# A convolution's 18 taps placed in one piece instead of spread over a query chunk, in a fused convolution, attention and expert kernel

## The chip, the cores and the metric

The kernel runs on one core of a Trainium2 chip. Its time is the device time of one execution in microseconds (us). Five engines work side by side and meet only at semaphores: TensorE (PE, with its weight loads as PEld), VectorE (DVE), ScalarE (ACT), GpSimd (POOL) and SyncE (SP), which issues the transfers. Each takes its own instructions strictly in the order in which they are written.

## The reference

Four images of 64 x 64 positions and 128 channels go through two layers.

Layer 0, the one that the change touches:

```python
c1 = conv_same(jax.nn.elu(x), W1, b1)         # 3x3, 128 -> 128 channels
c2 = conv_same(c1, W2, b2)                    # 3x3, 128 -> 256 channels
a, b = jnp.split(c2, 2, axis=-1)
c3 = a * jax.nn.sigmoid(b)
f = c3.reshape(B, N, C)                       # N = 4096 positions
q = f @ Wq + bq; k = f @ Wk + bk; v = f @ Wv + bv     # 4, 4 and 16 wide
dot = jnp.einsum('bnd,bmd->bnm', q, k) / scale
mask = jnp.tril(jnp.ones((N, N), jnp.float32), -1)    # strictly causal
dot = dot - (1.0 - mask) * 10000000000.0
dot = dot - jnp.max(dot, axis=-1, keepdims=True)
e = jnp.exp(dot) * mask
atten = jnp.einsum('bnm,bmd->bnd', e / (e.sum(-1) + 1e-10), v)
x = x + c3 + tile(atten, 8) @ W3 + b3
```

Layer 1 normalises, runs a 4-head attention over all 4096 positions (heads of 32), projects, and then a layer of 8 experts of which each position takes two. It makes up most of the time and is not changed.

## The kernel before

The 4096 positions are cut into J = 8 chunks of 512 (four tiles of 128). The four images ("batches") run one after the other in a hardware loop, the same instructions each time.

Each batch goes through: the first convolution; the **joint stage**; the preparation of layer 1 (`to_channels`, keys, queries, values); layer 1's attention; the experts. The joint stage holds the second convolution, layer 0's projections and its causal attention together. It is a loop over **query chunks** j = 0..7 (called row j here). In row j the attention of query chunk j is finished over the key blocks d = 0..j, while work for later rows is mixed in. TensorE's order is written out by hand:

- `scores0(nj, i)` (L1206): two matmuls, one pair of key tiles against a query chunk, into two PSUM banks; one exponential of ScalarE (L618) follows each pair. In step (j, d) the two pairs of the *next* step are issued.
- `values0(j, d)` (L1219): four matmuls on exponentials that were taken earlier.
- **Max tiles** (`max_tile`, L1184) of row j + 2: the causal softmax needs each query's maximum ahead of the exponentials, so 4(j + 3) tiles of scores are made, 16, 20, 24, 28 and 32 of them in rows 1 to 5, and VectorE reduces each one (L792; L797 for the four tiles on the diagonal, 128, 256, 384 and 512 wide). They go through two PSUM banks in turn: tile k waits (`s_mu`) until tile k - 2 is reduced.
- **Taps** (`conv2`, L1158) of convolution chunk j + 3, rows 0 to 4 only: 18 accumulating matmuls of 128x512, nine for the gate half and nine for the other. After the ninth, ScalarE takes the tanh (L594); after the eighteenth, VectorE's `gated` (L757, L759) makes c3, which `project0(j + 3)` (L1142 to L1145) reads at the end of row j.
- `finish0`, `shift_row` (L1230, L1195) early in row j, and `to_tokens0` (L1240) at its end.

Every step (j, d) has three places p = 0, 1, 2: after its first score pair, after its second, and after the values. `fill0` deals the taps and the max tiles out over these places; `taps_and_maxima` merges what falls on one place. From the same tables come the places of the other engines' parts: `TANH_AFTER` (behind which exponential the tanh stands on ScalarE) and `GATED_AFTER` (behind which max tile `gated` stands on VectorE). The wait of a chunk's first tap (`s_qk0s`, L1153 ff.) is for VectorE's `split0` (L766) of the chunk before.

In each row VectorE does, in this order: `divide0(j - 1)` (L815 to L819), `keep_shift` (L810), the max tiles with `gated` among them, `split0(j + 3)` and `residual0(j - 1)`.

Of the kernel before, what the change touches and what calls it, by code (L numbers as in the profile page):

```python
# [107 lines left out]
def shares(total, points):  # L108

    done = [round(total * k / points) for k in range(points + 1)]  # L110
    return [(done[k], done[k + 1]) for k in range(points)]


def fill0():

    taps, tiles = {}, {}
    for j in range(J):
        points = [(j, d, p) for d in range(j + 1) for p in range(3)]
        ahead = points[:max(1, round(0.8 * len(points)))]
        for point, cut in zip(ahead, shares(2 * TAPS2 if j + AHEAD < J else 0, len(ahead))):  # L120
            taps[point] = cut
        allowed = points[1:-1] if j else points
        for point, cut in zip(allowed, shares(CT * (j + 3) if j + 2 < J else 0, len(allowed))):
            tiles[point] = cut
    return taps, tiles


TAPS0, MAXIMA0 = fill0()


# [1383 lines left out]
```

## Time and profile before

| | |
|---|---|
| time, median of 3 runs | 4768.68 us (4767.32 to 4778.63) |
| the profiled execution's own time | 4776.55 us |
| its span, first to last instruction | 4774.8 us |
| TensorE busy | 91% of the span |
| VectorE busy | 69% |
| ScalarE busy | 57% |
| mean granted TensorE clock | 0.952 of full speed |
| rows 1 to 5 of the joint stage, first batch | 209.76 to 384.25 us |

The page counts matmuls in records; a tap (full f32) is two records, a max tile or a score matmul one. The ends of matmul records are modelled, so the distance between starts tells more than a record's length. "idle before <- X" is idle time of an engine ended by X. PEld is the same queue as PE: a wait before a weight load is a wait of TensorE's instruction stream, though earlier matmuls may still be running.

### The profile page before, as it was taken

What the parts mean: (1) busy time and instruction counts of PE and PEld (TensorE: products, weight loads), DVE (VectorE), ACT (ScalarE), POOL (GpSimd) and SP (SyncE); (2) the same over time, 40 slices, a digit from 0 to 9 for tenths busy, and PEclk for the clock granted to TensorE, in tenths of its full rate; (3) what the DMA queues carried; (4) which work ended last, traced back from release to release, by engine and by line L of the source; (5) the groups of instructions that cost most, each with busy time, mean ns of one, the idle gap of its engine ahead of it and who ended that gap; (6) DMA issues with size and microseconds to landing.
All of it is one profiled execution on the core that took longest, in us unless ns stands there. A gap on an engine that the chain in (4) does not pass through costs nothing.

```text
span 4774.8 us, 64582 instructions
## 1 busy us (share of the span) xinstructions
PE 4322.5 (91%) x20768; PEld 1922.2 (40%) x20768; DVE 3291.2 (69%) x3874; ACT 2701.1 (57%) x3296; POOL 599.0 (13%) x367
## 2 busy tenths in 40 slices
PE   6997999997899799999789979999978997999997
PEld 3443433334344333333434433333343443333334
DVE  1355889996236589999613658999861465899986
ACT  1124788883113488888311338888831134888873
POOL 1002011012100200100310020011030002001103
PEclk9999999997999999999799999999979998999997
DMA  1002000001000200000100020000010002000000
GB/s 48 0 1 45 22 14 14 8 8 44 7 1 1 57 16 9 14 8 8 46 5 1 1 60 14 8 14 8 7 49 3 1 1 60 14 8 14 13 3 18
DMA packets 75799, 80.60 MB, mean 17 GB/s; under 512 B 12688, under 2 KB 56880, under 8 KB 75440
## 3 DMA queue, kind: packets, MB, share of 16 engines
q1 hardware_dynamic: 75440, 76.07, 6.7%
q8 instruction: 194, 3.18, 0.3%
q14 instruction: 165, 1.35, 0.1%
HBM read 17.30 MB, written 8.39 MB: 5 GB/s over the span
## 4 chain that ended last, share of the span: by engine, by line
PE 85%; DVE 7%; issue 3%; SPq 3%; ACT 1%; POOL 0%; DMA 0%; DVEq 0%; ACTq 0%; POOLq 0%
PE ps L1352 24%; PE ps L1362 21%; PE ps L1158 11%; PE ps L1126 6%; PE ps L1484 5%; PE ps L1372 3%; PE ps L1219 3%; PE ps L1184 3%; PE ps L1206 2%; SPq L440 2%; DVE mx L792 1%; DVE work L871 1%; PE ps L1461 1%; PE ps L1302 1%; PE ps L1142 1%
## 5 line engine op out<-in xcount | busy, mean ns | idle before, releaser
L680 ACT ACTIVATE prob<-ps 128x1024 f32<-128x1024 f32 x2048 | 1986.1, 1024 | 405.7 <-PE ps L1352 405.7
L982 DVE TENSOR_TENSOR psums<-psums,prob 128x2048 f32<-128x2048 f32 x704 | 1633.0, 2320 | 44.8 <-ACT prob L680 28.0
L1352 PE MATMUL ps<-qst,kst 97*128 97x512 f32 x4096 | 1234.8, 424 | 22.8 <-DMA qst<-hi 22.8
L1362 PE MATMUL ps<-prob,v 128*32 128x512 f32 x8192 | 1086.0, 604 | 11.7 <-issue 7.7
L1352 PEld LDWEIGHTS ps<-qst,kst 97*128 97x128 f32 x4096 | 696.2, 189 | 964.4 <-ACT prob L680 802.7
L618 ACT ACTIVATE prob<-ps 128x1024 f32<-128x1024 f32 x288 | 289.0, 1024 | 506.1 <-PE ps L1206 505.3
L1158 PE MATMUL ps<-c,w 128*128 128x512 f32 x1152 | 560.5, 606 | 5.0 <-DVE k L766 5.0
L978 DVE TENSOR_TENSOR psums<-prob 128x2048 f32<-128x2048 f32 x160 | 404.0, 2525 | 206.0 <-ACT prob L680 206.0
L792 DVE TENSOR_REDUCE mx<-ps 128x1 f32<-128x512 f32 x448 | 302.5, 690 | 164.7 <-PE ps L1184 162.6
L1184 PE MATMUL ps<-k,q 128*128 128x512 f32 (+2 forms) x576 | 344.0, 613 | 31.7 <-DVE mx L792 20.1
L1362 PEld LDWEIGHTS ps<-prob,v 128*32 128x32 f32 x8192 | 165.2, 108 | 409.1 <-issue 370.9
L1158 PEld LDWEIGHTS ps<-c,w 128*128 128x128 f32 x1152 | 216.6, 193 | 205.6 <-issue 191.1
L1126 PE MATMUL ps<-c,w 128*128 128x512 f32 x576 | 264.7, 617 | 33.8 <-DVE c L751 33.8
L527 POOL TENSOR_TENSOR work<-work 128x512 f32<-128x512 f32 x28 | 89.7, 3204 | 1610.7 <-DVE work L934 1610.7
L505 POOL TENSOR_SCALAR_AFFINE_SELECT prob<-prob 128x128 f32<-128x128 f32 (+3 forms) x128 | 55.1, 455 | 1483.2 <-ACT prob L618 1483.2
L1484 PE MATMUL ps<-ew,xhT 128*128 128x512 f32 x512 | 228.3, 599 | 0.0
L708 ACT ACTIVATE prob<-ps,psums 128x128 f32<-128x128 f32 x512 | 146.4, 369 | 114.7 <-PE ps L1484 114.7
L1206 PE MATMUL ps<-q,k 128*128 128x512 f32 x576 | 193.6, 427 | 11.1 <-ACT prob L618 11.1
L1302 PE MATMUL ps<-con,work 128*128 128x128 f32 x256 | 60.8, 385 | 141.8 <-DVE work L871 141.8
L1184 PEld LDWEIGHTS ps<-k,q 128*128 128x128 f32 x576 | 107.1, 189 | 189.9 <-DVE mx L792 100.8
L1126 PEld LDWEIGHTS ps<-c,w 128*128 128x128 f32 x576 | 111.1, 196 | 173.9 <-issue 141.6
L574 ACT ACTIVATE c<-ps,b 128x512 f32<-128x512 f32 x32 | 22.1, 689 | 260.8 <-PE ps L1126 260.8
(154 smaller groups left out, 3260.2 us busy)
## 6 DMA issues: line engine op xcount, KB each, us to landing
kst<-prob SPq DMA_DIRECT2D x192, 128.0 KB, 2.4
qst<-hi SPq DMA_DIRECT2D x256, 64.0 KB, 2.0
prob<-in_x SPq DMA_DIRECT2D x16, 512.0 KB, 6.1
qst<-lo SPq DMA_DIRECT2D x128, 64.0 KB, 2.0
out<-work SPq DMA_DIRECT2D x32, 256.0 KB, 2.3
w<-in_L_conv_W SPq DMA_DIRECT2D x4, 1152.0 KB, 9.1
w<-in_L_conv_W SPq DMA_DIRECT2D x4, 576.0 KB, 7.6
ew<-in_L_ffn_expert_w SPq DMA_DIRECT2D x1, 512.0 KB
```

The source lines that it names most:

```text
L618: act.activation(prob[:, n % RING, 0:2, :], ps[:, bank:bank + 2, :], ACT.Exp, scale=0.25).then_inc(s_e0, 1)
L680: act.activation(prob[:, kt % RING, 2 * h2:2 * h2 + 2, :], ps[:, bank:bank + 2, :], ACT.Exp, scale=float(P) ** -0.5).then_inc(s_e1, 1)
L792: ins = dve.tensor_reduce(mx[:, qt, c:c + 1], ps[:, m % 2, :], AX_X, ALU.max)
L978: dve.tensor_tensor(group, prob[:, (kt - 1) % RING, :, :], prob[:, kt % RING, :, :], ALU.add).then_inc(s_sum, 1)
L982: dve.tensor_tensor(group, group, prob[:, kt % RING, :, :], ALU.add).then_inc(s_sum, 1)
L1126: last = mm(ps[:, 2 + j % 2, :], w1[:, k, :], inner(c0, j, k // 3, k % 3), start=(k == 0), stop=(k == 8))
L1158: last = mm(ps[:, conv_bank(j) + half, :], w2[:, k, P * half:P * half + P], inner(c1, j, k // 3, k % 3), start=(k == 0), stop=(k == TAPS2 ...
L1184: mm(ps[:, k % 2, 0:w], q0[:, j, P * qt:P * qt + P], k0[:, c, 0:w], start=True, stop=True).then_inc(s_ms, 1)
L1206: last = mm(ps[:, pair_bank0(n) + k, :], k0[:, kt // CT, P * (kt % CT):P * (kt % CT) + P], q0[:, j, :], start=True, stop=True)
L1352: last = mm(ps[:, bank + i, :], kst[0:97, h, P * kt:P * kt + P], qst[0:97, c % 2, h, :], start=True, stop=True)
L1362: last = mm(ps[D * h:D * h + D, 6, :], v1[:, kt, D * h:D * h + D], prob[:, kt % RING, h, :], start=(kt == 0), stop=(kt == T - 1))
L1484: last = mm(ps[:, 2 * (t % 3) + half, :], xhT[:, P * t:P * t + P], ew[:, 4 * half:4 * half + 4, :], start=True, stop=True)
```

## The change

The taps of a chunk are no longer dealt over the first 80% of a row's places but all put on its first place, (j, 0, 0):

```diff
     for j in range(J):
         points = [(j, d, p) for d in range(j + 1) for p in range(3)]
-        ahead = points[:max(1, round(0.8 * len(points)))]
+        ahead = points[:1]
         for point, cut in zip(ahead, shares(2 * TAPS2 if j + AHEAD < J else 0, len(ahead))):
             taps[point] = cut
         allowed = points[1:-1] if j else points
```

Before, rows 0 to 4 had their 18 taps on 2, 5, 7, 10 and 12 places (row 1: 4, 3, 4, 3, 4). The max tiles keep their places. For TensorE, in row 1 (L1206 score matmuls, L1158 taps, L1219 values, L1230 `finish0`, L1195 `shift_row`, L1184 max tiles), before:

```order
L1206 MATMUL ps<-q,k 128x512 x2
L1158 MATMUL ps<-c,w 128x512 x4
L1219 MATMUL ps<-prob,v 32x512 x4
L1226 REGISTER_ALU
L1230 MATMUL ps<-w,work 128x129 x4
L1195 MATMUL ps<-con,mneg 1x128 x4
L1201 REGISTER_ALU
L1206 MATMUL ps<-q,k 128x512 x2
L1182 REGISTER_ALU
L1184 MATMUL ps<-k,q 128x512
L1158 MATMUL ps<-c,w 128x512
L1184 MATMUL ps<-k,q 128x512
```

and after:

```order
L1206 MATMUL ps<-q,k 128x512 x2
L1158 MATMUL ps<-c,w 128x512 x18
L1219 MATMUL ps<-prob,v 32x512 x4
L1226 REGISTER_ALU
L1230 MATMUL ps<-w,work 128x129 x4
L1195 MATMUL ps<-con,mneg 1x128 x4
L1201 REGISTER_ALU
L1206 MATMUL ps<-q,k 128x512 x2
L1182 REGISTER_ALU
L1184 MATMUL ps<-k,q 128x512 x2
L1182 REGISTER_ALU
L1184 MATMUL ps<-k,q 128x512
```

The 14 taps that stood between the max tiles of this row now stand ahead of its values. On VectorE in the same row, `gated` (L757, L759) moves from behind the row's next to last max tile to behind its first:

```order
@@ -130,4 +130,7 @@
 L790 REGISTER_ALU
 L792 TENSOR_REDUCE mx<-ps 128x1
+L757 TENSOR_SCALAR work<-work 128x512
+L723 REGISTER_ALU
+L759 SCALAR_TENSOR_TENSOR c<-ps,b,work 128x512
 L790 REGISTER_ALU
 L792 TENSOR_REDUCE mx<-ps 128x1
```

On ScalarE the tanh (L594) moves ahead by one to four exponentials. No instruction is added or removed on any engine, and the orders of GpSimd and SyncE are the same.

## Rows read from the trace of the kernel before

**Rows 1.** The page: busy time of the engines; the chain that ended last, by engine

```profile
PE 4322.5 (91%) x20768; PEld 1922.2 (40%) x20768; DVE 3291.2 (69%) x3874; ACT 2701.1 (57%) x3296; POOL 599.0 (13%) x367
PE 85%; DVE 7%; issue 3%; SPq 3%; ACT 1%; POOL 0%; DMA 0%; DVEq 0%; ACTq 0%; POOLq 0%
```

**Rows 2.** TensorE in time, row 1: start, us, what, xcount [idle before]

```profile
218.10 0.73 PE L1206 MATMUL ps<-q,k 128*128 128x512 f32 x2
...
220.34 1.02 PE L1158 MATMUL ps<-c,w 128*128 128x512 f32 x2
...
221.43 1.02 PE L1158 MATMUL ps<-c,w 128*128 128x512 f32 x2
...
236.36 1.03 PE L1142 MATMUL ps<-c,wq 128*16 128x512 f32 x2 [0.82 <-DVE c L759]
```

**Rows 3.** Taps in the stretches of rows 1 to 5: length, TensorE busy (records)

```profile
218.10:236.40 18.30, 14.24 (x28) 5.21 (x28) 1.00 0.00 0
248.15:271.31 23.16, 15.22 (x30) 5.50 (x30) 1.00 0.00 1
282.19:308.38 26.19, 16.49 (x32) 5.78 (x32) 1.00 0.01 1
319.26:349.61 30.35, 16.55 (x32) 5.72 (x32) 1.00 0.00 1
358.78:382.84 24.06, 0.00 (x0) 0.00 (x0) 1.00 0.00 1
```

**Rows 4.** Waits of the weight loads in row 5's stretch: total us, times, longest

```profile
PEld ps L1184 <- DVE mx L792: 10.7, 23, 1.1
```

**Rows 5.** VectorE in time, row 5 (no taps), its max tiles

```profile
360.28 4.55 DVE L792 TENSOR_REDUCE mx<-ps 128x1 f32<-128x512 f32 x7
364.75 0.29 DVE L797 CUSTOM_DVE_ANT_0 ps<-ps,con 128x128 f32<-128x128 f32 x1
364.95 0.14 DVE L797 DVE_READ_ACCUMULATOR2_ANT mx<- 128x1 f32 x1
365.99 3.87 DVE L792 TENSOR_REDUCE mx<-ps 128x1 f32<-128x512 f32 x6 [0.89 <-PE ps L1184]
...
379.79 3.27 DVE L792 TENSOR_REDUCE mx<-ps 128x1 f32<-128x512 f32 x5 [0.73 <-PE ps L1184]
383.10 0.70 DVE L797 CUSTOM_DVE_ANT_0 ps<-ps,con 128x512 f32<-128x512 f32 x1
```

**Rows 6.** VectorE in time, row 1: `gated`, and the instruction behind it

```profile
235.10 0.42 DVE L757 TENSOR_SCALAR work<-work 128x512 f32<-128x512 f32 x1
235.55 0.75 DVE L759 SCALAR_TENSOR_TENSOR c<-ps,b,work 128x512 f32<-128x512 f32 x1
236.22 0.69 DVE L797 CUSTOM_DVE_ANT_0 ps<-ps,con 128x512 f32<-128x512 f32 x1
```

**Rows 7.** TensorE in time, row 0's last place

```profile
199.65 0.68 PE L1184 MATMUL ps<-k,q 128*128 128x384 f32 x2
...
203.06 1.89 PE L1142 MATMUL ps<-c,wq 128*16 128x512 f32 x2
```

**Rows 8.** TensorE in time, row 4: two score pairs, two tiles between

```profile
345.92 0.62 PE L1206 MATMUL ps<-q,k 128*128 128x512 f32 x2
...
347.74 0.73 PE L1206 MATMUL ps<-q,k 128*128 128x512 f32 x2 [0.37 <-ACT prob L618]
```

**Rows 9.** Windows: length, busy PE, PEld, DVE, ACT, POOL, granted clock

```profile
199.90:203.30 3.40, 1.59 (x5) 0.54 (x5) 2.85 (x6) 0.00 (x0) 0.00 (x0) 0.97 0.00 0
203.40:206.80 3.40, 3.40 (x6) 0.53 (x5) 0.85 (x3) 0.12 (x1) 0.00 (x0) 0.55 0.00 0
268.20:271.60 3.40, 2.09 (x7) 0.86 (x6) 2.99 (x6) 1.02 (x1) 0.00 (x0) 1.00 0.00 0
271.60:275.00 3.40, 3.40 (x20) 1.32 (x18) 1.13 (x4) 1.43 (x2) 0.00 (x0) 1.00 0.00 0
```

**Rows 10.** Line L1142, whole trace: what ended TensorE's waits before it

```profile
  DVE c L759: 15.2, 16
```

## The prediction

> **What bounds the kernel now.** I read the page first: TensorE is busy for 91% of the span, and 85% of the chain that ended last is TensorE's, 7% VectorE's [rows 1]. So the question is where TensorE waits in the joint stage and whether the change adds to it. Second, TensorE's order of time in row 1 of the first batch [rows 2]: taps and max tiles alternate, and a tap and a tile together take 221.43 - 220.34 = 1.09 us. A tile alone takes about 0.22 of that (a score pair of the same shape and kind takes 0.43 to 0.45, two matmuls), so a tap takes 0.87. Third, VectorE's order of time in row 5, the one row before the change that has max tiles but no taps [rows 5]: full tiles follow each other there every (4.55 - 0.69)/6 = 0.645 us, and the waits of TensorE's weight loads for those reductions add up to 10.7 us in 23 places [rows 4]. With a tap between two tiles the reduction (0.645) is hidden in 1.09 us of TensorE's work. Without one, two PSUM banks for the tiles tie TensorE to VectorE's pace. In rows 1 to 4 the kernel before is bound by TensorE; in row 5 it is bound by VectorE.
>
> **The unit of the sum.** Taps have the same number and length wherever they stand. So I take each row's stretch from the score pair behind `shift_row` to the end-of-row projection, which holds all max tiles of the row: 18.26 us in row 1 (218.10 to 236.36 [rows 2]), 23.16, 26.19 and 30.35 in rows 2 to 4 [rows 3]. They hold 14, 15, 16 and 16 taps (28, 30, 32 and 32 records [rows 3]), at 0.87 each 12.2, 13.1, 13.9 and 13.9. Left without the taps are 6.1, 10.1, 12.3 and 16.4 us. The taps themselves come back in full ahead of the row's values, where nothing is beside them that TensorE waited for: no gain and no loss there. The question is how long the stretch without taps really lasts.
>
> **VectorE's work in a stretch.** Row j has 4(j + 2) full tiles at 0.645 and four on the diagonal. Those take from about 0.34 (0.29 and the tail of its read) to about 0.76 (0.70 and the tail) [rows 5], 2.2 for the four. `gated` moves in front of the row's second tile: 236.22 - 235.10 = 1.12 us [rows 6]. Before, it stood near the end, where part of it showed as a wait of the projection (0.82 in row 1 [rows 2]). Now it stands where TensorE has both tile banks full and nothing else to do until it is over. Sums for rows 1 to 4: 12 x 0.645 + 2.2 + 1.1 = 11.0; 13.6; 16.2; 18.8.
>
> **What VectorE doesn't fill.** Row 5's stretch took 24.06 us [rows 3] for 28 x 0.645 + 2.2 = 20.3 of tiles. VectorE stood idle 0.89, 0.73 and the like after each of the four value groups in it ([rows 5] show two), about 0.77 each, 3.1 together: TensorE is 1.0 us at the values and the two banks run dry. The last 0.8 is the start and end. In rows 1 to 4, 0, 1, 2 and 3 value groups lie in the stretch. That gives 11.8, 15.2, 18.5 and 21.9.
>
> **Score pairs.** In these rows a pair has one buffer and waits for the exponential before it: two pairs with two tiles between are 347.74 - 345.92 = 1.82 us apart [rows 8], where two tiles take VectorE 1.29. Most of the difference disappears in the tiles under way; I take 0.25 for each such place, one in row 3 and four in row 4: 18.8 and 22.9. The bounds are nothing and 0.53 each.
>
> **Loss of rows 1 to 4.** 11.8 - 6.1 = 5.7; 15.2 - 10.1 = 5.1; 18.8 - 12.3 = 6.5; 22.9 - 16.4 = 6.5. Together 23.8 us in a batch. The projection's waits for c3 that end are in this already, since they are in the 6.1 to 16.4.
>
> **Row 0.** Its second place has four tiles that lose their nine taps and get `gated`: 0.9 us of tiles becomes about 3.0 (0.3, then 0.69 + 1.12 + 0.65 of VectorE, and the last tile). Its last place, 3.41 us now with `gated` in it [rows 7], becomes about 2.0. Net + 0.7.
>
> **What is moved beside the taps.** On ScalarE the tanh goes ahead of one to four exponentials. Its input is there half-way through the 18 taps, and the next exponential's scores come only behind them, so it delays nothing. The 15.7 us in which no new pair is issued starve ScalarE, which isn't the bound (57% [rows 1]); the values behind the taps need exponentials that are done by then. The first tap's wait for `split0` is the same as before. GpSimd's and SyncE's orders are unchanged, and no DMA is moved.
>
> **TensorE's clock.** The granted clock fell to 0.55, the lower of the two levels (1.2 and 2.4 GHz), right after 3.40 us in which TensorE had only a few tiles in VectorE's pace (1.59 us of records). After another such stretch with 2.09 us of records it stayed at full speed, and so it did through all of row 5 [rows 9, 3]. The new rows 1 and 2 begin with eight and six tiles with no score pair among them, thinner than row 5. I expect one fall in a batch there. While VectorE sets the pace, a slower tile costs little; a score pair costs 0.4 more and the projection up to 1.5. I take 1.5 us per batch, between 0 (row 5 had none) and 5.
>
> **The sum.** 23.8 + 0.7 + 1.5 = 26.0 us in a batch, in four batches 104. On the profiled execution's 4776.55 us this is 4880.6. That execution stood 7.9 above the median 4768.68, so the forecast for the median is **4872 us**, 2.2% slower.
>
> **A rule that speaks against this.** The Trainium skill ("TensorE: Matmul & The Clock Gate", the section on HAM oscillation) advises to issue all matmuls of an accumulation together ahead of the next wait, so that the array stays at its full clock, and reports a large gain from it. The trace shows full clock through rows 2 to 5, taps spread or absent [rows 3], so here that rule has little to give. Another one speaks for the forecast: "Perfetto Trace Analysis", the section on optimization strategy, says that where different engines bind in different regimes, interleaving the regimes may help; this change takes such an interleaving apart.
>
> **The rivals.**
>
> *The loss is mostly covered* (4830). The same mechanism, but VectorE's gaps behind the value groups close, because TensorE no longer comes late with tiles, and `gated` fits beside the start of the tiles. Off go 6 x 0.77 and 4 x 1.12 in a batch: 24.5 - 9.1 = 15.4, in four 62. For it: the gaps come from a close race between 1.0 us of values and two tiles in hand. Against it: row 5 had every one of them.
>
> *The clock falls and stays low* (4910). In rows 1 and 2 TensorE runs at the lower level through the whole stretch and the projection behind it. Its 10.1 us of row 2 become 20.2 against VectorE's 15.2, row 1's 12.2 against 11.8, and two projections of 2.8 us double: 5.0 + 0.4 + 5.6 = 11.0 a batch, 44 in all, in place of the 6 in the forecast. For it: the fall after thin tiles [rows 9]. Against it: row 5 and the second stretch of [rows 9].
>
> *Not slower* (4753). One mechanism: c3 is ready early in the row, so the projection's 16 waits for it, 15.2 us in the whole trace [rows 10], end, and nothing takes their place because the tiles' reductions hide beside TensorE's score pairs and values. It decides where VectorE's sum of a stretch is below TensorE's rest without taps; that would need 11.0 below 6.1, 13.6 below 10.1, 16.2 below 12.3 and 18.8 below 16.4. None holds. Only if tiles cost VectorE much less than in row 5 could it happen. The rule on accumulations in one piece would end here too.
>
> **Chances.** Forecast 0.71, mostly covered 0.15, low clock 0.10, not slower 0.04. The forecast's own range is 4846 to 4895. The range 4826 to 4905 takes in the covered case and ends just short of the low clock. A change under 0.3% can't be told from none here. Slower by more than that: 0.95; within it: 0.02; faster: 0.03.
>
> **What would show it.** In the changed profile: 18 taps in a row in rows 0 to 4, 15.7 us each at full clock. Then stretches of rows 1 to 4 of about 11.8, 15.2, 18.8 and 22.9 us. In them VectorE's reductions lie end to end at 0.645, and weight loads of L1184 wait for "DVE mx", far more than before. The projection no longer waits for L759. The wait for L1184 that grows in total by some 70 to 110 us is the sign of the main step; if VectorE still idles for TensorE between tiles, the step is wrong. Rows 5 to 7 and layer 1 must stay as they are; a loss there would be a cause that I don't see. The forecast is wrong if the stretches come out near their TensorE rests, or if the clock in them is at the lower level for longer than one short fall.

## The result: slower by 3.1%, and the profile after

The changed kernel takes **4923.03 us** (median of 4 runs, 4915.46 to 4925.32) against 4772.17 us before (median of 4 runs): a ratio of 1.0312, 95% interval 1.0294 to 1.0331, or 151 us, 37.7 in a batch. The forecast was 4872 us with a range of 4826 to 4905. The direction was right, the size was not: 26 us a batch were expected.

The page of the changed kernel, the lines that answer to [rows 1]:

```profile
PE 4424.3 (90%) x20768; PEld 1946.2 (40%) x20768; DVE 3282.1 (67%) x3874; ACT 2699.0 (55%) x3296; POOL 599.2 (12%) x367
PE 83%; DVE 8%; issue 4%; SPq 2%; ACT 2%; POOL 0%; DMA 0%; DVEq 0%; ACTq 0%; POOLq 0%
```

The counts of instructions are the same. VectorE is busy for 9 us less in total, yet its share of the chain rises. TensorE's busy time rises by 102 us with not one matmul more. That is a first sign that some of its matmuls now run at the lower clock.

TensorE in time in the new row 2 of the first batch (start, us, what, records, idle before):

```profile
244.74 15.62 PE L1158 MATMUL ps<-c,w 128*128 128x512 f32 x36
...
263.33 0.73 PE L1206 MATMUL ps<-q,k 128*128 128x512 f32 x2
264.22 0.73 PE L1184 MATMUL ps<-k,q 128*128 128x512 f32 x2 [0.15 <-DVE xt L819]
265.58 0.49 PE L1184 MATMUL ps<-k,q 128*128 128x512 f32 x1 [0.64 <-DVE mx L792]
267.30 1.07 PE L1184 MATMUL ps<-k,q 128*128 128x512 f32 x2 [1.22 <-DVE mx L792]
268.87 0.80 PE L1184 MATMUL ps<-k,q 128*128 128x512 f32 x1 [0.51 <-DVE mx L792]
...
274.03 1.94 PE L1219 MATMUL ps<-prob,v 128*32 128x512 f32 x8
...
281.91 1.03 PE L1142 MATMUL ps<-c,wq 128*16 128x512 f32 x2
```

The 18 taps stand in one piece and take the 15.6 us that they should. Behind them the tiles wait for VectorE again and again, and at the end the projection no longer waits for L759 (compare the last of [rows 2]). The value group takes 1.94 us where row 2's took 1.06 before: the clock. VectorE at the same time:

```profile
264.83 0.69 DVE L792 TENSOR_REDUCE mx<-ps 128x1 f32<-128x512 f32 x1
265.44 0.42 DVE L757 TENSOR_SCALAR work<-work 128x512 f32<-128x512 f32 x1
265.89 0.75 DVE L759 SCALAR_TENSOR_TENSOR c<-ps,b,work 128x512 f32<-128x512 f32 x1
266.56 1.28 DVE L792 TENSOR_REDUCE mx<-ps 128x1 f32<-128x512 f32 x2
268.13 0.69 DVE L792 TENSOR_REDUCE mx<-ps 128x1 f32<-128x512 f32 x1 [0.29 <-PE ps L1184]
...
270.98 1.29 DVE L792 TENSOR_REDUCE mx<-ps 128x1 f32<-128x512 f32 x2 [0.59 <-PE ps L1184]
...
276.73 1.99 DVE L792 TENSOR_REDUCE mx<-ps 128x1 f32<-128x512 f32 x3 [1.90 <-PE ps L1184]
```

`gated` lies between the first two reductions, as the order said, and there the engine has no gap. But from 268 us on VectorE has gaps of 0.29 and 0.59 us, and one of 1.90 after the value group, where row 5 has 0.7 to 0.9 [rows 5]. VectorE is not the only bound in this stretch: TensorE at half speed comes late as well. The granted clock of this stretch (length, busy PE, PEld, DVE, ACT, POOL, clock):

```profile
261.10:264.50 3.40, 3.25 (x23) 2.14 (x20) 1.85 (x7) 0.40 (x1) 0.00 (x0) 1.00 0.00 0
264.50:267.90 3.40, 1.54 (x5) 0.49 (x4) 3.27 (x6) 0.63 (x1) 0.00 (x0) 0.91 0.00 0
267.90:271.30 3.40, 2.90 (x7) 1.73 (x6) 1.96 (x5) 0.66 (x1) 0.00 (x0) 0.50 0.00 0
```

TensorE had the first five tiles of the row and the wait for `gated` (1.54 us of records in 3.40), and then the clock was at the lower level. "The lower level" is a granted clock of 0.50; a window of which a part is at it shows a mean between 0.50 and 1.00. The stretches of rows 1 to 4 are, from the score pair behind `shift_row` to the projection:

| row | before, spread | before, less its taps | forecast | after, four batches | of it at the lower clock |
|---|---|---|---|---|---|
| 1 | 18.26 | 6.1 | 11.8 | 13.97, 14.27, 14.27, 14.27 | 7.6, 9.9, 10.1, 10.0 |
| 2 | 23.16 | 10.1 | 15.2 | 18.58, 16.34, 19.42, 19.40 | 10.2, 3.4, 13.1, 13.1 |
| 3 | 26.19 | 12.3 | 18.8 | 23.76, 22.18, 22.15, 22.16 | 13.7, 6.8, 6.8, 6.8 |
| 4 | 30.35 | 16.4 | 22.9 | 23.92, 24.85, 24.86, 24.89 | 3.4, 6.8, 6.8, 6.8 |

Before, none of the sixteen stretches had any time at the lower clock. Row 2 of the changed kernel in batches 1 and 2:

```profile
263.33:281.91 18.58, 14.70 (x39) 6.91 (x39) 14.11 (x28) 5.12 (x5) 1.71 (x4) 0.72 0.00 0
1493.09:1509.43 16.34, 12.60 (x39) 6.00 (x38) 14.16 (x28) 5.12 (x5) 1.72 (x4) 0.90 0.00 0
```

Row 5 is unchanged, 29.17 us from `finish0` to `finish0` in both kernels, and so are rows 6 and 7 (19.3 and 19.2).

### The profile page after: what moved, and what is told of

Same layout as the page of the kernel before. It is cut to its first block, busy times and chain, and to the rows that moved or that the text cites. A ratio compares the mean times of both kernels' runs of the same rounds, so it can differ in the third digit from the quotient of the medians.

```text
span 4923.5 us, 64582 instructions
## 1 busy us (share of the span) xinstructions
PE 4424.3 (90%) x20768; PEld 1946.2 (40%) x20768; DVE 3282.1 (67%) x3874; ACT 2699.0 (55%) x3296; POOL 599.2 (12%) x367
## 4 chain that ended last, share of the span: by engine, by line
PE 83%; DVE 8%; issue 4%; SPq 2%; ACT 2%; POOL 0%; DMA 0%; DVEq 0%; ACTq 0%; POOLq 0%
PE ps L1352 24%; PE ps L1362 21%; PE ps L1158 10%; PE ps L1126 5%; PE ps L1484 5%; PE ps L1372 3%; PE ps L1219 3%; PE ps L1184 3%; PE ps L1206 2%; DVE mx L792 2%; SPq L440 1%; DVE work L871 1%; PE ps L1461 1%; PE ps L1302 1%; PE ps L1142 1%
## 5 line engine op out<-in xcount | busy, mean ns | idle before, releaser
L1158 PE MATMUL ps<-c,w 128*128 128x512 f32 x1152 | 517.7, 605 | 6.2 <-DVE k L766 6.2
L792 DVE TENSOR_REDUCE mx<-ps 128x1 f32<-128x512 f32 x448 | 296.9, 688 | 129.4 <-PE ps L1184 127.3
L1184 PE MATMUL ps<-k,q 128*128 128x512 f32 (+2 forms) x576 | 277.0, 525 | 82.1 <-DVE mx L792 60.7
L1158 PEld LDWEIGHTS ps<-c,w 128*128 128x128 f32 x1152 | 220.8, 193 | 273.4 <-issue 270.7
L1126 PE MATMUL ps<-c,w 128*128 128x512 f32 x576 | 263.6, 615 | 33.9 <-DVE c L751 33.9
L1206 PE MATMUL ps<-q,k 128*128 128x512 f32 x576 | 210.0, 458 | 14.2 <-ACT prob L618 14.1
L1184 PEld LDWEIGHTS ps<-k,q 128*128 128x128 f32 x576 | 118.3, 215 | 262.3 <-DVE mx L792 195.0
```

Of the source, the lines that this page charges most:

```text
L792: ins = dve.tensor_reduce(mx[:, qt, c:c + 1], ps[:, m % 2, :], AX_X, ALU.max)
L1126: last = mm(ps[:, 2 + j % 2, :], w1[:, k, :], inner(c0, j, k // 3, k % 3), start=(k == 0), stop=(k == 8))
L1158: last = mm(ps[:, conv_bank(j) + half, :], w2[:, k, P * half:P * half + P], inner(c1, j, k // 3, k % 3), start=(k == 0), stop=(k == TAPS2 ...
L1184: mm(ps[:, k % 2, 0:w], q0[:, j, P * qt:P * qt + P], k0[:, c, 0:w], start=True, stop=True).then_inc(s_ms, 1)
L1206: last = mm(ps[:, pair_bank0(n) + k, :], k0[:, kt // CT, P * (kt % CT):P * (kt % CT) + P], q0[:, j, :], start=True, stop=True)
```

## Experiments

All times are medians on one chip per group, with the kernel before run beside them. The changed kernel was not run again; the kernel before came to 4772.2 to 4774.6 us in all groups, so a difference from the changed kernel's 4923.0 carries an error of 2 or 3 us from that alone.

**e1, gated first.** On VectorE in rows 1 to 4 (the call of `gated` among the max tiles stays in row 0 alone; that part of the edit is left out here):

```diff
                 for j in range(J):
+                    if j and j + AHEAD < J:
+                        gated(j + AHEAD)
                     if j:
                         divide0(j - 1)
```

> The changed kernel, with VectorE's gated(j + 3) of rows 1 to 4 moved from behind the row's first max tile to the front of the row, ahead of divide0, where VectorE is idle while TensorE is at the values and finish0 behind the taps. Theory A (the tiles of rows 1 to 4 go at VectorE's pace, so all that VectorE does between them adds to the time, and low clock adds some 12 us a batch to that): 4 x 1.12 us a batch less, 18 us in all, about 4905. Rival B (the loss is the low clock and not VectorE's pace): no change beyond 5 us, unless the clock record changes with it. Rival C (VectorE's gap at gated was filled by TensorE's other work): 4923.

Measured: 4870.63 us, 1.0204 of the kernel before (1.0175 to 1.0234), 52 us under the changed kernel and not 18 (4905 was expected). So `gated` cost more than its 1.12 us. The windows of single stretches (row 2 in batches 1 and 2, row 3 in batches 1 and 2) show what the rest is:

```profile
261.70:276.17 14.47, 11.54 (x40) 5.31 (x39) 13.16 (x26) 5.13 (x5) 1.72 (x4) 1.00 0.00 0
1475.10:1491.60 16.50, 13.71 (x40) 6.50 (x39) 13.03 (x26) 5.13 (x5) 1.72 (x4) 0.79 0.00 0
300.78:321.43 20.65, 17.60 (x56) 7.76 (x55) 15.64 (x30) 6.86 (x7) 1.72 (x4) 0.83 0.00 1
1516.21:1534.76 18.55, 15.16 (x55) 6.72 (x54) 15.61 (x30) 6.87 (x7) 1.72 (x4) 1.00 0.00 0
```

The same instructions in the same order take 14.47 or 16.50 us, and 18.55 or 20.65, in one execution of one kernel. VectorE's busy time is nearly the same in both of a pair; the clock is not. Some 6.8 us at the lower clock cost 2.0 and 2.1 us: 0.30 for each. In row 1 the price was less: 12.65 us with 8.4 at the lower clock against 10.93 with none, 0.21 for each. The stretches without any lower clock are 10.93, 14.47, 18.55 and 21.5 us, and with `gated`'s 1.12 put back 12.1, 15.6, 19.7 and 22.6. The forecast was 11.8, 15.2, 18.8 and 22.9. Over the whole trace the time at the lower clock went from 594 us to 493; 101 at 0.30 is 30 us, and `gated` itself 18: together 48 of the 52. Theory A holds for `gated`; what it had left out is that without `gated` in the tiles TensorE's pause is shorter and the clock falls less often.

**e2, filler.** The changed kernel with one line more in `max_tile`:

```diff
+                    if 3 <= j <= 6 and m >= 2:
+                        mm(ps[:, 7, 0:384], q0[:, j, P * qt:P * qt + P], k0[:, 0, 0:384], start=True, stop=True)
```

> The changed kernel with a filler matmul of 128x384 (about 0.16 us at full clock, into a bank that nothing reads) behind each max tile but the first two of rows 1 to 4: 80 fillers a batch, all in time that TensorE spends waiting for VectorE's reductions. Its purpose is to keep TensorE's clock at the upper level. Theory A: the granted clock in the four stretches goes to 1.0 and the time falls by some 12 us a batch, to about 4875, the forecast for the changed kernel. Rival B (low clock is nearly all of the loss): 4800 or less. Rival D (low clock costs nothing, VectorE sets the pace anyway and my reckoning of the tiles was short): 4923 or up to 10 more, with the clock at 1.0.

Measured: 4887.06 us (1.0242, 1.0223 to 1.0260). 320 matmuls more, and 36 us less. The forecast of 48 was missed, and the clock was not at 1.0 throughout: rows 1, 2 and 4 still had 3.4 us at the lower level in every batch. The first two tiles and the wait for `gated` have no filler, which may be why; but that is so in row 3 too, and row 3 had none. The filler isn't free either: row 3, at full clock, took 20.7 us, 1 more than the 19.7 above. Time at the lower clock went from 594 us to 468 over the trace. Only 11 of the 36 us were gained in the four stretches (2.8 a batch). Another 13.5 came at the borders between rows, most of them between rows 1 and 2, where the changed kernel's low clock reached past the stretch; the windows are shown further down. The rest lies elsewhere in the trace. Added work that makes the kernel faster rules out the rival by which the lower clock costs nothing. That it is nearly all of the loss is ruled out by e5 below, where the stretches have no time at the lower clock and 84 us remain.

**e3 and e4, half a reduction,** in the changed kernel and in the kernel before. Half of each full tile's maximum is left out:

```diff
-ins = dve.tensor_reduce(mx[:, qt, c:c + 1], ps[:, m % 2, :], AX_X, ALU.max)
+ins = dve.tensor_reduce(mx[:, qt, c:c + 1], ps[:, m % 2, 0:CH // 2], AX_X, ALU.max)
```

> The changed kernel with every full max tile reduced over only 256 of its 512 columns (half of the maximum is left out), the matmuls as they are. A reduction then takes about 0.42 us instead of 0.69, and a round over the two banks about 0.51 per tile instead of 0.645. Theory A: 72 full tiles in rows 1 to 4 a batch, 0.13 less each, is 10 us, row 5 gives 4, and less waiting means fewer clock falls, up to 10 more: 4923 less 55 to 95, about 4850, against a gain of at most 20 for the same edit in the kernel before. Rival B (only the clock): a gain as small as in the kernel before, unless the clock record rises.

> The kernel before with the same edit: full max tiles reduced over 256 of 512 columns. All theories: with a tap between two tiles the reduction is hidden, so only row 5 (28 tiles at 0.13, 3.8 us a batch) and the last tiles of rows 0 to 4 gain: 15 to 25 us in all, about 4750. If it gained as much as the same edit in the changed kernel, the reductions would bound both kernels alike and theory A would fall.

Measured: 4827.16 us (1.0115) in one piece, 96 less than the changed kernel; 4743.43 us (0.9939) spread, 29 less than the kernel before. A reduction of 256 columns takes 0.42 us. Rows 2 and 3 of e3:

```profile
261.45:275.23 13.78, 10.77 (x40) 5.25 (x39) 9.94 (x28) 5.12 (x5) 1.71 (x4) 1.00 0.00 0
299.85:317.64 17.79, 14.33 (x55) 6.72 (x54) 11.43 (x32) 6.60 (x7) 1.71 (x4) 1.00 0.00 1
```

The same edit is worth three times as much where the taps are in one piece. Part of that is the clock, as e3 also has 127 us less at the lower level (594 to 468). Rows 2 and 3 of e3 are at full clock, so they show the pace by itself: 1.8 and 1.9 us less than the 15.6 and 19.7 above. The kernel before gained 0.5 and 0.6 in the same rows (e4: 22.63 for 23.16, 25.59 for 26.19), again a factor of three. So with the taps in one piece the reductions bind; where the taps are spread, they are hidden but for row 5 and the ends. Both gains lie just beyond what was expected. In one piece still 84 us of loss remain against e4, although VectorE is busy for only 9.94 of 13.78 us. With the shorter reductions VectorE waits 0.26 to 0.33 us for a matmul again and again in row 2, at full clock: with two banks, a tile's matmul and the way to VectorE count in each round, and not the reduction alone.

**e5, gated first and filler** (the two edits together, the filler 256 wide).

> The changed kernel with both edits: gated in front of the row (as in e1_gate_first) and a shorter filler of 128x256 behind each max tile of rows 1 to 4 but the first two. Theory A2 (pace of the tiles costs some 25 us a batch, 4.5 of them for gated; each us at the lower clock inside a stretch adds about 0.3): in e1 a row without low clock took 10.9, 14.5, 18.6 and 21.5 us; if the fillers hold the clock, all rows of all batches take that plus up to 0.5 for the fillers, together 65.5 to 67.5 a batch, and the time is 4850 to 4860. Rival (the low clock was only a companion and costs nothing, rows differ for another reason): rows keep lengths such as 16.5 for row 2 with the clock at 1.0, and the time stays at 4870 or above.

Measured: 4858.54 us (1.0172, 1.0156 to 1.0187). Rows 2 of batches 1 and 2, and row 3:

```profile
264.14:279.20 15.06, 13.21 (x58) 7.66 (x57) 13.18 (x26) 5.13 (x5) 1.72 (x4) 1.00 0.00 0
1475.40:1490.46 15.06, 13.22 (x57) 7.66 (x57) 13.19 (x26) 5.13 (x5) 1.72 (x4) 1.00 0.00 0
303.81:323.06 19.25, 17.12 (x78) 9.55 (x77) 15.61 (x30) 6.86 (x7) 1.72 (x4) 1.00 0.01 2
```

No stretch of any batch has time at the lower clock, and all batches agree within 0.07 us: 11.09, 15.06, 19.25 and 22.8. These are e1's full-clock rows and 0.2 to 1.3 us for the fillers, 68.2 together where 65.5 to 67.5 was expected. The scatter between the batches of the changed kernel was the clock, and nothing else. What is left, 84 us over before, is the pace of the tiles with the clock taken out of the stretches; the fillers are 11 of it (2.7 a batch).

**e8, one piece in row 4 alone.**

```diff
-        ahead = points[:max(1, round(0.8 * len(points)))]
+        ahead = points[:1 if j == 4 else max(1, round(0.8 * len(points)))]
```

> The kernel before with the 18 taps in one piece in row 4 alone; rows 0 to 3 spread as they were. Theory A2: row 4's stretch without taps goes from 16.4 to 22.6 us at full clock and to 24.9 with the falls that the changed kernel had in this row: 25 to 34 us in all, 4797 to 4806. Rival (the falls in row 4 come from the rows ahead, not from its own sparse tiles): the stretch shows no low clock and takes 22.6. Rival B (clock only): under 10 us.

Measured: 4807.24 us (1.0066, 1.0051 to 1.0082), 32.7 us over before, as theory A2 said. Row 4 in batches 1 and 2:

```profile
327.12:351.01 23.89, 20.27 (x71) 8.71 (x70) 18.99 (x36) 8.63 (x9) 1.72 (x4) 0.93 0.00 1
1521.64:1547.38 25.74, 21.80 (x71) 10.15 (x70) 18.99 (x36) 8.63 (x9) 1.72 (x4) 0.80 0.00 1
```

Rows 1 to 3 keep their old lengths to 0.01 us. Row 4 has 3.4 us at the lower clock in one batch and 10.2 in the others, though the rows ahead of it are dense as before: the falls are its own. 6.8 us more of them cost 1.85, 0.27 for each. The stretch itself came out longer than the 24.9 that was expected with falls, as three batches had 10.2 us at the lower clock where the changed kernel had 6.8.

**e6, transposes later; e9, taps over 90% of the places; e10, both.** The kernel before, with `to_tokens0(j - 1)` in row j + 1:

```diff
+                        if d == 0 and j >= 2:
+                            to_tokens0(j - 2)
                         values0(j, d)
...
-                        if d == j and j:
-                            to_tokens0(j - 1)
+                to_tokens0(J - 2)
                 finish0(J - 1)
```

and, for e9, `round(0.9 * len(points))` in place of 0.8.

> The kernel before with to_tokens0(j - 1) moved from the end of row j to row j + 1, behind its first score pair and first taps, ahead of its first values. Now TensorE waits 1.21 us at the end of each of rows 1 to 4 for VectorE's split0 before these transposes, with a score pair and taps behind them that need not wait for all of it. The score pair (0.43) then hides in the wait and the transposes' latency too: 0.5 to 0.8 us less in each of rows 1 to 5, 8 to 14 us in all, 4758 to 4764. Rival (the first tap waits for the same split0, so only the order of the waits changes): 4772.

> The kernel before with the taps spread over 90% of a row's places instead of 80%: 3, 5, 8, 11 and 14 places in rows 0 to 4 instead of 2, 5, 7, 10 and 12. More of the last tiles get a tap beside them (rows 2 to 4 now end with two to four bare tiles and waits of up to 1.22 us for their reductions), but gated and the projection come later by up to 1.2 us. By theory A2 the tiles gain 1 us in rows 2 to 4, the projection loses as much: 4765 to 4780, no clear difference. Rival (any further spreading helps): under 4760.

> The kernel before with both edits that made it faster: to_tokens0 a row later and the taps spread over 90% of the places. They act at different places (the end of rows 1 to 4, and row 0), so the gains of 14.6 and 12.9 us should add: about 4747. If they share a wait (both gain at the border of rows 0 and 1, where the clock also falls): 4755 to 4760.

Measured: e6 4759.92 us (0.9971, 0.9959 to 0.9984); e9 4761.62 us (0.9964, 0.9950 to 0.9977); e10 **4747.34 us** (0.9944, 0.9930 to 0.9957), faster than both kernels. The gains add, as expected. TensorE at the border of rows 1 and 2, in the kernel before:

```profile
241.50 0.63 PE L1240 MATMUL ps<-con,c 128*128 128x128 f32 x4 [1.26 <-DVE v L770]
```

and in e10:

```profile
237.08 0.73 PE L1206 MATMUL ps<-q,k 128*128 128x512 f32 x2
238.28 1.96 PE L1158 MATMUL ps<-c,w 128*128 128x512 f32 x4 [0.46 <-DVE k L766]
240.07 0.60 PE L1240 MATMUL ps<-con,c 128*128 128x128 f32 x4
```

A wait of 1.26 became one of 0.46. For e9 no clear change had been expected. Its stretches of rows 1 to 4 last as long as they did (18.26, 23.06, 26.3, 30.1), but those of rows 2 and 4 now hold one tap more, 16 and 17, and a tap (0.87) is gone from the border ahead of each: 0.9 us gained in each of the two rows. And row 0, which I had left out, is shorter: 27.8 to 27.9 us from its second key pair to row 1's taps, where it was 30.97 in three batches and 28.71 in one. The last four tiles of row 0 were the bare ones of [rows 7]; now they have taps beside them. From those tiles to the first tap of row 1, first batch, in the kernel before and in e9:

```profile
199.65:209.76 10.11, 6.73 (x23) 2.32 (x19) 5.30 (x12) 2.81 (x4) 0.11 (x1) 0.83 0.00 1
```

```profile
193.50:205.13 11.63, 9.15 (x30) 4.11 (x29) 5.45 (x12) 2.81 (x4) 0.10 (x1) 1.00 0.00 1
```

With taps in it the piece stays at full clock here (in the other batches it has 0.2 us at the lower level), and the tiles' waits of 0.64 and 1.17 us for their reductions are gone (the projection waits 0.92 us for c3 instead). It is the changed kernel's loss in reverse, both halves of it; how the gain divides between them no run shows. Over the whole trace e9's time at the lower clock is no less than before (463 us for 459), so this reading holds for the piece and not for the total.

**e11, a tile inside the values.** e10, and in row 5 one max tile between the second and third matmul of a value group (the lines that hand this tile over are left out):

```diff
                     for g in range(4):
+                        if g == 2 and between is not None:
+                            max_tile(*between)
                         last = mm(ps[32 * g:32 * g + 32, 6, :], v0[:, 4 * d + g, :],
```

> The same kernel, and in row 5, the row whose tiles go at VectorE's pace with no tap between them, one max tile is taken between the second and third matmul of each value group, so that TensorE is never away from the two tile banks for a whole group (1.0 us). In the sum of the prediction each group cost VectorE 0.77 us of idle time. Theory A2 (those gaps are the price of a value group on top of VectorE's pace): 4 gaps of 0.77 shrink to 0.3 or less, about 2 us a batch, 8 less than e10_both_edits. Rival (the gap is a cost of the score pairs and the order, not of the values): no change.

Measured: 4759.04 us, 11.7 over e10: neither expectation held. A value group in row 5 of e10:

```profile
362.04 1.07 PE L1219 MATMUL ps<-prob,v 128*32 128x512 f32 x8
363.03 0.61 PE L1184 MATMUL ps<-k,q 128*128 128x512 f32 x2
```

and of e11 (where the values have line 1221):

```profile
360.17 1.05 PE L1221 MATMUL ps<-prob,v 128*32 128x512 f32 x4
361.16 0.50 PE L1184 MATMUL ps<-k,q 128*128 128x512 f32 x1
361.59 1.05 PE L1221 MATMUL ps<-prob,v 128*32 128x512 f32 x4
362.57 0.39 PE L1184 MATMUL ps<-k,q 128*128 128x256 f32 x1
```

Half the group takes as long as the whole, 0.99 us: the four matmuls, each on its own 32 columns of the array, run beside each other, and cutting them into two pairs doubles their time. Row 5 went from 29.2 to 32.3 us, 3.1 for four groups. The tile in the middle buys back little of that. Whether the gap of 0.77 could be closed in another way was not tried.

## Why the prediction was wrong

**What bounds rows 1 to 4.** Right at full clock. Taps between tiles hide the reductions; without them the tiles wait for VectorE. The waits of tile weight loads for L792 rose from 100.8 us to 195.0 over the trace, 94 us, where 70 to 110 was named (before, and after):

```profile
PEld ps L1184 <- DVE mx L792: 100.8, 211, 1.5
PEld ps L1184 <- DVE mx L792: 195.0, 311, 1.8
```

e3 against e4 shows it by an edit: 96 us against 29, and three to one in rows 2 and 3 at full clock. The prediction named VectorE's idling for TensorE between tiles as the sign against this step. That sign did appear, in the parts at the lower clock (gaps of 0.29 and 0.59 us). At full clock VectorE is busy for 13.16 of 14.47 us (row 2 of e1), so the step holds there, and in the rest it was only half of the story.

**The size of that term.** Right. It was 23.8 us a batch with `gated` in it. At full clock it measured 12.1 + 15.6 + 19.7 + 22.6 = 70.0, less 44.9 of TensorE's rest: 25.1.

**`gated` in front of the second tile.** Its 1.12 us is as it was, but I took it for VectorE's time alone. It also gives TensorE its longest pause in the row (1.22 us in rows 2 to 4, 1.50 in row 1), and by e1 it brings falls of the clock with it: moving it away was worth 52 us in all and not 18.

**TensorE's clock: the step that failed.** I took 1.5 us a batch, between 0 and 5. In the stretches alone it measured 9.8: 79.8 us, the mean of a batch's four, less the 70.0 at full clock. Two things were wrong in it. I expected one fall in a batch, in row 1 or 2; there are falls in all four rows, 27 to 37 us at the lower clock in the four stretches of a batch. I had taken row 5 as the proof that VectorE's pace alone keeps the clock up. But row 5 has six tiles, two score pairs and a value group in each step and nothing like `gated`. Rows 1 to 4 begin with four to eight bare tiles and `gated` among them. I had said so of rows 1 and 2 and gave it too little weight; rows 3 and 4, with five and four tiles there, fell as well (e8 for row 4). The prediction itself had named a clock at the lower level for longer than one short fall as a sign of being wrong. And "while VectorE sets the pace, a slower tile costs little" was wrong: each us at the lower clock cost 0.29 inside the stretches (9.8 for 33.9 in a batch), and 0.20 to 0.31 in the pairs of e1 and e8. The two engines work in a ring over two banks, so the matmul's time is in the round (the gaps of 0.29 in VectorE's rows above). Value groups double (1.94), and so does part of the projection.

**Row 0.** + 0.7 us was forecast. From its second key pair to row 1's first taps it took 30.97, 28.71, 30.96 and 30.96 us before and 28.72, 30.39, 28.74 and 30.39 after: 0.8 shorter in the mean. The scatter of 2 us in both kernels hides a term of that size; in the first batch the granted clock of this piece was 0.89 before and 1.00 after.

**What is left.** By the spans 37.2 us a batch were lost (4923.5 - 4774.8, over four). 25.1 for the pace, 9.8 for the clock in the stretches and - 0.8 for row 0 leave 3.1. That is the clock as well, at the borders between the rows: the taps of row 2 take 16.5 to 16.7 us from start to start in batches 2 to 4 and not 15.5, and the projection's first pair in row 1 takes 1.89 and not 1.03. e2 gives the same borders at full clock. From row 1's projection to row 2's stretch, the changed kernel in batches 1 and 2, then e2:

```profile
237.40:263.33 25.93, 24.67 (x87) 10.75 (x86) 5.30 (x20) 3.74 (x5) 0.00 (x0) 0.95 0.00 1
1465.06:1493.09 28.03, 26.86 (x88) 11.71 (x87) 5.32 (x20) 3.74 (x5) 0.00 (x0) 0.87 0.00 1
```

```profile
1457.88:1482.55 24.67, 23.41 (x88) 10.64 (x87) 5.14 (x20) 3.74 (x5) 0.00 (x0) 1.00 0.00 1
```

The three borders together are 3.4 us a batch longer than in e2, for 7.1 us at the lower clock: 0.48 for each. That is more than in the stretches; TensorE is busy for most of this time (26.86 of 28.03 us) and hardly waits for another engine. So the clock cost some 13 us a batch in all, where the prediction had 1.5. The forecast of 26.0 fell short of 37.2 by 11.2 us a batch: 11.7 for the clock, 1.3 for the pace and - 1.5 for row 0 make 11.5.

**The rivals.** The low clock (4910, chance 0.10) came nearest to the time and named what the forecast had too small. Its price was built otherwise: whole stretches of rows 1 and 2, where there were parts of all four. The covered case is out: VectorE idled after each value group, and moving `gated` away gained. Not slower is out by the table above.

**The rule on accumulations in one piece** (the Trainium skill, "TensorE: Matmul & The Clock Gate", HAM oscillation), which that section gives for loops over thin matrices that wait for transfers, was set aside because the clock was up in rows 2 to 5 anyway. The trace shows the other side of it: the piece itself is dense, but what it leaves behind is not, and the clock fell there, from no time in sixteen stretches to 3.4 to 13.7 us in each. The same page of the Trainium skill, in its section on the second failure mode, tells of a kernel in which frequent small pauses of TensorE between groups of matmuls made the clock fall and rise. The trace agrees: the clock fell in all sixteen stretches. By that the forecast should have had a larger clock term. The advice on interleaving regimes (the Trainium skill, "Perfetto Trace Analysis", the section on optimization strategy) agrees with the result, with e8 (32.7 us lost by taking one row's interleaving apart) and with e9.

## What to carry to other kernels

Dense matmuls between small ones that wait for another engine do two jobs: they hide the other engine's pace, and they keep TensorE's clock up. When they are taken out, reckon both; here two thirds of the loss was the pace (25 of 37 us a batch) and one third the clock (13). If the same stretch has different lengths in different passes of a loop, look at the granted clock of each before anything else.

## What the runs showed of the hardware

- Filler matmuls in waits made the kernel faster: 320 of them, 36 us less (e2), with 468 us at the lower clock in place of 594.
- The time at the lower clock costs a stretch that waits for VectorE 0.2 to 0.3 us for each us (pairs of equal stretches in e1 and e8), not nothing. Between the rows, where TensorE hardly waits, it cost 0.48 (changed kernel against e2).
- Four matmuls with 128x32 weights on different column groups take 0.99 us together, two of them 0.98 (e11).
